# Gate times up made wholly on GpSimd, the quantiser's least step held in PSUM

**Profiler page.** One profiled execution on the slowest core, in us unless ns is written; L12 is line 12 of the kernel. 1 busy time (PEld: TensorE's weight loads), 2 busy tenths in 40 slices (PEclk: granted clock), 3 DMA queues, 4 the chain that ended last, 5 costly groups with the idle time before them and its releaser, 6 DMA issues. The chain is left out here.

```text
span 1915.3 us, 63179 instructions
## 1 busy us (share of the span) xinstructions
PE 1390.9 (73%) x21895; PEld 953.8 (50%) x21896; DVE 1473.2 (77%) x3767; ACT 1199.0 (63%) x3126; POOL 1205.7 (63%) x1248
## 2 busy tenths in 40 slices
PE   3469999798897355455266777766787689998857
PEld 3435555465564244344134444444455466666646
DVE  7877777665564798888489999999995578888848
ACT  8638888656665687888245454555453467777746
POOL 6658777633333887765246666666675477777747
PEclk9999999999999777777589999999999999999969
DMA  8537767789996576665424444444444112222229
GB/s 260 189 121 194 194 190 195 174 186 201 214 219 184 168 195 181 163 165 154 108 63 95 95 95 93 89 89 94 89 82 92 48 48 52 51 53 49 54 75 291
DMA packets 495361, 256.33 MB, mean 134 GB/s; under 512 B 359358, under 2 KB 484865, under 8 KB 494721
## 3 DMA queue, kind: packets, MB, share of 16 engines
q1 hardware_dynamic: 482658, 219.11, 47.2%
q0 software_dynamic: 12576, 35.67, 6.1%
HBM read 79.52 MB, written 73.44 MB: 80 GB/s over the span
## 5 line engine op out<-in xcount | busy, mean ns | idle before, releaser
L213 PE MATMUL ps<-all_late,l_xq_T 128*128 128x352 f16 x1536 | 256.9, 320 | 121.7 <-DVE ffn_h L697 93.3
L213 PEld LDWEIGHTS ps<-all_late,l_xq_T 128*128 (+1 forms) x1536 | 148.5, 100 | 216.3 <-DVE ffn_h L697 113.8
L213 PE MATMUL ps<-l0moe_W,all_xT_all 128*128 128x16 f16 (+2 forms) x1152 | 190.6, 312 | 38.5 <-ACT all_xT_all L889 22.3
L1421 POOL TENSOR_TENSOR all_late<-experts_se,all_mhalf 128x4 f32<-128x4 f32 (+1 forms) x77 | 76.5, 994 | 160.0 <-DVE experts_se L1530 153.8
L608 PE MATMUL ps<-all_late,ffn_hT 128*128 128x256 f16 x1088 | 132.3, 276 | 58.6 <-ACT l_xq_T L655 57.5
L396 ACT ACTIVATE ffn_fq_big<-ps 128x704 bf16<-128x704 f32 x64 | 48.5, 757 | 191.3 <-DVE ps L389 191.3
L754 POOL TENSOR_TENSOR ffn_h<-ffn_th,ffn_up 128x352 f32<-128x352 f32 x64 | 59.6, 931 | 164.7 <-DVE ps L389 164.7
L2274 POOL TENSOR_TENSOR all_late<-ret_pm,all_late 128x512 f16<-128x512 f32 x128 | 145.7, 1160 | 19.3 <-ACT all_late L2180 19.3
L608 PEld LDWEIGHTS ps<-all_late,ffn_hT 128*128 128x128 f16 x1088 | 102.7, 99 | 92.8 <-ACT l_xq_T L655 61.8
L213 PEld LDWEIGHTS ps<-l0moe_W,all_xT_all 128*128 128x128 f16 x1152 | 84.0, 100 | 120.5 <-ACT all_xT_all L889 26.0
L213 PE MATMUL ps<-moe_E,experts_gT 128*128 x864 | 119.1, 279 | 15.8 <-DMA experts_gT<-slots_dram 11.5
(11 more groups left out here) (296 smaller groups left out, 4689.3 us busy)
## 6 DMA issues: line engine op xcount, KB each, us to landing
rows_dram<-all_late SPq DMA_DIRECT2D x72, 256.0 KB, 2.5
ret_v<-ret_vpad SPq DMA_DIRECT2D x256, 64.0 KB
front_xin<-x SPq DMA_DIRECT2D x16, 512.0 KB, 4.3
x_dram<-front_x SPq DMA_DIRECT2D x16, 512.0 KB, 5.0
all_late<-x_dram SPq DMA_DIRECT2D x64, 128.0 KB
z_dram<-all_late SPq DMA_DIRECT2D x64, 128.0 KB
both_zin<-z_dram SPq DMA_DIRECT2D x16, 512.0 KB, 4.5
both_xin<-x SPq DMA_DIRECT2D x16, 512.0 KB, 4.1
```

The source lines that it names most:

```text
L213: mm = pe.matmul(out, lhs[a], rhs[b], start=first and n == 0, stop=last and n == 2, skip_group_check=True)
L1421: pool.tensor_tensor(rows[:, n % 4, which, :, 0], se[:, u, which], power[:, which], ALU.pow).then_inc(s_time, 1)
```

**Starting point.**

| | value |
|---|---|
| times of 3 runs | 1914.02, 1916.29, 1916.92 us (median 1916.29) |
| the profiled execution | 1917.14 us, span 1915.3 us |
| busy over the span | PE 73%, PE weight load 50%, DVE 77%, ACT 63%, POOL 63% |
| first and last gate/up matmul of the phase | 955.5 us, 1456.4 us |
| first statistics, last output activation of the phase | 936.8 us, 1487.3 us |

**Reference program.**

```python
def fp4_quant_dequant(x):                     # blocks of 16 along the last dim
    scale = jnp.max(jnp.abs(xb), axis=-1, keepdims=True) / 6.0
    scale = jnp.maximum(scale, jnp.float32(1e-12))
    xn = xb / scale
    idx = jnp.searchsorted(_MID, jnp.abs(xn))
    q = _GRID[idx] * jnp.sign(xn) * scale
...
def _L1_ffn_ref(x, w_gate, w_up, w_down):     # 256 -> 704 -> 256
    gate = fp4_linear(x, w_gate)
    y = fp4_linear(x, w_up)
    h = jax.nn.silu(gate) * y
    return fp4_linear(h, w_down)
...
xn = _layernorm(x, axis=-1)                   # (x - m) / sqrt(v + 1e-5)
g = _silu(_L1_ffn_ref(xn, ...))
```

**Change tried.** The second half of up is now copied by ScalarE too, into a third buffer of `up`, and both halves are multiplied on GpSimd. The gate/up matmuls of a half wait for ScalarE's Silu and copy of the tile before. The addition of epsilon and the negation of the mean move from VectorE to GpSimd. The least step 1e-12 becomes a tensor in PSUM, and the step is made with scalar_tensor_tensor. GpSimd's value product moves ahead of the gate product in its order.

```diff
+class QuantLeast(Quant):
     def dve_step(self, dve, t):
         u = t.slot
         dve.wait_ge(self.am, done(t))
+        dve.scalar_tensor_tensor(self.step[:, u], self.amax[:, u], 1 / 6, self.least[:, 0:self.blocks + 1],
+                                 ALU.mult, ALU.max).then_inc(self.st, 1)
+class QuantApart(QuantLeast):
+    def dve_step(self, dve, t):
         dve.wait_ge(self.xq, free(t))
-        dve.tensor_scalar(self.step[:, u], self.amax[:, u], 1 / 6, 1e-12, ALU.mult, ALU.max).then_inc(self.st, 1)
+        super().dve_step(dve, t)
...
-        up0 = ph.sb("up0", [P, LAG, half])
+        up = ph.sb("up", [P, LAG + 1, half])
...
-        nq = Quant(ph, "nq", U * D, 1.0, work=[ps[:, 7, :]],
+        nq = QuantLeast(ph, "nq", U * D, 1.0, work=[ps[:, 7, :]],
...
+        least = spare[:, at[-1] + 64:at[-1] + 128]
+        fq.least = nq.least = least
...
# TensorE, project(k)
-                        pe.wait_ge(s_th[0], prev(t))
-                        pe.wait_ge(s_upc, prev(t))
-                    else:
-                        pe.wait_ge(s_h[1], prev(t))
+                    pe.wait_ge(s_th[k], prev(t))
+                    pe.wait_ge(s_upc[k], prev(t))
...
# ScalarE
-            def up_copy(t):
-                act.wait_ge(s_up[0], done(t))
-                act.activation(up0[:, t.slot], upp[0], ACT.Copy, scale=1 / WS).then_inc(s_upc, 1)
+            def up_copy(k):
+                def stage(t):
+                    act.wait_ge(s_up[k], done(t))
+                    act.wait_ge(s_h[k], (free, prev)[k](t))
+                    act.activation(up[:, (t.slot, LAG)[k]], upp[k], ACT.Copy, scale=1 / WS).then_inc(s_upc[k], 1)
+                return stage
...
-            pipeline(act, TILES, [(K, sigmoid(0)), (K, up_copy), (6, even(lambda p: nq.act_magic(act, p))),
-                                  (K + 5, hidden_hi), (K, sigmoid(1)), (K + 8, output), (3, even(normalise)),
+            pipeline(act, TILES, [(K, sigmoid(0)), (K, up_copy(0)), (6, even(lambda p: nq.act_magic(act, p))),
+                                  (K + 5, hidden_hi), (K, sigmoid(1)), (K, up_copy(1)), (K + 8, output), (3, even(normalise)),
...
# VectorE: variance, swish
-                dve.wait_ge(s_mv, done(p))
-                dve.wait_ge(s_shift, free(p))
-                dve.tensor_scalar(away[:, p.slot], mv[:, p.slot, :, 0], -1.0, None, ALU.mult)
-                dve.tensor_scalar(ve[:, p.slot], mv[:, p.slot, :, 1], EPS_LN, None, ALU.add).then_inc(s_ve, 1)
...
-                dve.scalar_tensor_tensor(h[:, u, half:FF], th[:, u, 1], 1 / WS, upp[1],
-                                         ALU.mult, ALU.mult).then_inc(s_h[1], 1)
...
# GpSimd: rsqrt, swish, order
+                pool.tensor_scalar(ve[:, p.slot], mv[:, p.slot, :, 1], EPS_LN, None, ALU.add).then_inc(s_ve, 1)
+                pool.tensor_scalar(away[:, p.slot], mv[:, p.slot, :, 0], -1.0, None, ALU.mult).then_inc(s_away, 1)
...
-                pool.wait_ge(s_upc, done(t))
-                pool.wait_ge(s_th[0], done(t))
-                pool.wait_ge(fq.v, free(t))
-                pool.tensor_tensor(h[:, u, 0:half], th[:, u, 0], up0[:, u], ALU.mult).then_inc(s_h[0], 1)
-            pipeline(pool, TILES, [(K + 1, swish),
+                for k in range(2):
+                    pool.wait_ge(s_upc[k], done(t))
+                    pool.wait_ge(s_th[k], done(t))
+                    pool.wait_ge(fq.v, free(t))
+                    pool.tensor_tensor(h[:, u, k * half:(k + 1) * half], th[:, u, k], up[:, (u, LAG)[k]], ALU.mult).then_inc(s_h[k], 1)
+            pipeline(pool, TILES, [(K + 4, lambda t: fq.pool_value(pool, t)),
+                                   (K + 1, swish),
                                    (2, even(rsqrt)),
-                                   (K + 4, lambda t: fq.pool_value(pool, t)),
```

More of the change, by code:

```diff
@@ L372, in shaped @@
         return v
-class QuantApart(Quant):
+class QuantLeast(Quant):
     def dve_step(self, dve, t):
@@ L542, in phase_norm_ffn @@
             "stats mv ve rstd shift xn hi lo pass")
-        s_up, s_th, s_h = ([ph.sem(f"{n}{k}") for k in range(2)] for n in ("up", "th", "h"))
-        s_upc, s_down, s_g, s_const, s_whi, s_wlo = ph.sems("upc down g const whi wlo")
+        s_up, s_upc, s_th, s_h = ([ph.sem(f"{n}{k}") for k in range(2)] for n in ("up", "upc", "th", "h"))
+        s_down, s_g, s_const, s_whi, s_wlo, s_least, s_away = ph.sems("down g const whi wlo least away")
         s_stage = [ph.sem(f"stage{n}") for n in range(len(jobs))]
@@ L614, in _ @@
         def _(act):
-            prime(act, s_xn, s_hi, *s_th, s_upc, s_g)
+            prime(act, s_xn, s_hi, *s_th, *s_upc, s_g)
             fq.prime_act(act)
@@ L668, in _ @@
         def _(dve):
-            prime(dve, s_stats, s_mv, s_ve, s_h[1])
+            prime(dve, s_stats, s_mv)
             fq.prime_dve(dve)
             nq.prime_dve(dve)
+            dve.memset(least, 1e-12).then_inc(s_least, 1)
+            dve.wait_ge(s_least, 1)
             def statistics(t):
@@ L679, in variance @@
                 dve.wait_ge(s_stats, U * p.n + U + LAG)
+                dve.wait_ge(s_shift, free(p))
                 through(dve, s_pass)
@@ L710, in _ @@
             pipeline(dve, TILES, [(0, statistics),
-                                  (K + 1, swish),
                                   (K + 2, maxima),
@@ L729, in _ @@
         def _(pool):
-            prime(pool, s_rstd, s_shift, s_lo, s_h[0])
+            prime(pool, s_ve, s_away, s_rstd, s_shift, s_lo, *s_h)
             fq.prime_low(pool)
@@ L734, in rsqrt @@
             def rsqrt(p):
+                pool.wait_ge(s_mv, done(p))
+                through(pool, s_pass)
+                pool.tensor_scalar(ve[:, p.slot], mv[:, p.slot, :, 1], EPS_LN, None, ALU.add).then_inc(s_ve, 1)
+                pool.tensor_scalar(away[:, p.slot], mv[:, p.slot, :, 0], -1.0, None, ALU.mult).then_inc(s_away, 1)
                 pool.wait_ge(s_ve, done(p))
@@ L738, in rsqrt @@
                 pool.wait_ge(s_rstd, done(p))
+                pool.wait_ge(s_away, done(p))
                 pool.tensor_tensor(shift[:, p.slot], away[:, p.slot], rstd[:, p.slot], ALU.mult).then_inc(s_shift, 1)
```

**Effect.** Faster: a run takes 3.9% less time than it did.

| | before | after |
|---|---|---|
| median | 1916.06 us | 1840.44 us (1839.25 to 1841.74, 4 runs) |
| profiled span | 1915.3 us | 1839.7 us |
| ratio | | 0.9607, 95% interval 0.9590 to 0.9624 |

The kernel is 75.6 us faster. That is outside the range of 1854 to 1890 us; the direction was forecast, the size was too small.

What follows compares the result with a forecast made beforehand. VectorE was taken to bound the norm and feed-forward phase at 8.2 us a tile, then the TensorE and ScalarE circle at 7.3. 0.9 us on some 52 tiles, 44 us net, gave 1872 us, 8 in 10 between 1854 and 1890.

Steps and rivals of the forecast that it cites:

- What bound the kernel before: Norm and feed-forward phase: VectorE, 92% busy, bounds it at 16.4 us per pair of tiles, 8.2 us a tile.
- its step: VectorE's 45-element operation, 0.91 us; expected about 0.2 with an operand in PSUM, 2 x 0.7 less per pair.
- its negation: VectorE's two-element negation of the mean, 1.11 us per pair of tiles, taken off VectorE by the change.
- How far VectorE and GpSimd would go: Per pair of tiles, VectorE falls to 11.6 us, 5.8 a tile; GpSimd comes to 13.2 us, 6.6 a tile.
- the circle of TensorE and ScalarE: Down product waits for output activation, behind the second half in ScalarE's order; binds after at 7.2 us, taken as 7.3.
- even tiles: Tiles where ScalarE does two more operations first, a little over the circle's 7.2 us; 7.3 taken.
- The count of tiles: A gain of 0.9 us on some 52 tiles of the norm and feed-forward phase, 47 us.
- what was taken off it: First tiles, at clock 0.81, gain less; last ones nothing or lose a little: 47 us becomes 44 net.
- The strongest way to the other side: GpSimd's strict order and ScalarE's second copy waiting on one buffer stretch a tile to 8.3 us: 1922 us; no separate chance.

**Why the prediction had the direction right and the size wrong.**

**What bound the kernel before: right.** The prediction said that VectorE's length set 8.2 us per tile, and that its step (0.91 us for 45 elements) and its negation (1.11 us for two) were short work drawn out while GpSimd ran. With the least value moved to PSUM alone, the step fell by 0.71 us to 0.20, the tile by 0.70 us to 7.52, and the kernel took 1881.65 instead of 1916.15 us. From 1060 to 1360 us of the kernel before, every one of these instructions, 37 steps and 18 negations, ended within 0.05 us of a GpSimd instruction's end. With the least value in SBUF instead of PSUM in the kernel after, the new form of the step waited too, up to 1.15 us. The Trainium skill, SBUF — State Buffer, section SBUF: two separate sides, says that VectorE and GpSimd share a port pair that one of them holds for a whole instruction, and that a VectorE instruction with two SBUF inputs takes part in this against a GpSimd instruction that reads SBUF. The traces agree: 0.35 us on average with the second input in SBUF, 0.19 with it in PSUM.

**How far VectorE and GpSimd would go: right.** VectorE was to need 5.8 us per tile and is busy for 85% of 6.86 us, 5.8. GpSimd was to need 6.6 and is busy for 94%, 6.4.

**What would bind after: right in kind, mis-sized; this is the step that failed.** The prediction named the circle of TensorE and ScalarE: down product, gate and up products, Silu, the new copy of the second half of up, output activation, and back to the next down product. It put the circle at 7.2 us, then at 7.3, as ScalarE does two more operations first on even tiles. It measured 6.86. The sum added whole durations of rows (2.0 + 1.95 + 1.95 + 0.46 + 0.47 + 0.38), but in the rows most of these start before the recorded end of the one ahead: the copy 0.35 us behind Silu's start, which lasts 0.48. From start to start the products took 1.86 and 3.93 us instead of 5.9, and ScalarE's three steps with the handover 1.16 instead of 1.31. The trace of before held the circle without the copy, measured: its last gate and up tiles, with no norm work, took 6.44 us each (1450.82 - 1444.38). With the 0.36 us that a copy adds from start to start, that is 6.80, which is what the last such tiles take after. The even tiles were not late by much: one tile of each pair took 6.85 to 6.93 us, the other 6.82 or 6.83.

**The count of tiles: held, but not what was taken off it.** The gain per tile was multiplied by 52 tiles, and 3 us were taken off for the first tiles, at a lower clock, and for the last. With the measured 1.37 us per tile instead of 0.9, 52 tiles give 71.2 us, and the phase's last output activation came 70.8 us earlier. So of the 31.6 us between the forecast of 1872 and the 1840.44 measured, some 24 are the size of the circle and some 3 what was taken off. The first tiles did not gain less: the first output activation came 9.55 us earlier, although the granted clock was 0.86 from 950 to 1000 us. That part hangs on the product's move: with the move alone the first output activation started at 1010.1 us, in the two kernels that left the product split at 1019.7 and 1020.2. The remaining 4.8 us lie behind the phase (below).

**The strongest way to the other side: not seen.** As a risk, the prediction had GpSimd's strict order, with one buffer between it and ScalarE's second copy, stretch the tile to 8.3 us. The kernel after shows no wait of that copy for GpSimd. With the output activation moved ahead of that copy the kernel took 1825.34 us and a tile 6.69. Only there did the copy begin to wait for that buffer, 11.1 us over 200 us. The wait is real, but it lies below 6.86 us.

**The main cause.** Per pair of tiles VectorE's order held 2.4 us of waiting for GpSimd inside three short instructions: 2 x 0.71 us in the two steps and 1.11 - 0.16 = 0.95 us in the negation, where 0.16 is what the addition of the same shape took. It held 1.0 us of gate product and 1.1 us of idle time ahead of the steps besides. The change takes all of it off, so that the tile falls from VectorE's 8.22 us to the 6.86 us of the circle. Neither half does that alone. With the least value and the variance moved but the product split, the kernel took 1863.06 us and a tile 7.17 us: in every second tile VectorE waited for GpSimd's last product of the hidden quantiser, which stood behind its gate product, and that had waited for VectorE. With the product moved alone it took 1872.49 us: 18 of 34 tiles already ran at 6.82 to 6.93 us, but in the others the waits inside VectorE's short instructions piled up, TensorE stood up to 4.0 us, and its granted clock fell to 0.50. All together took 1840.44 us.

**What stays open.** Behind the phase 4.8 us fell out, nearly all of it in the retention phase, whose code is the same. Its projections ran from 1492.0 to 1813.2 us before, 321.2 us, and 316.6 us after. In its steady part every third group of projections took 5.2 instead of 5.5 us at the same granted clock of 1.00. It was 321.3 and 320.6 us in the two runs that left the product split, and 314.9 to 317.7 us in the four that moved it. What ties one to the other wasn't tried. Nor was the move of the product run without the value product's earlier place in GpSimd's order, so how the gain parts between these two is open.

**What to carry to other kernels.**

When engines hand work round in a circle, measure the circle from start to start in a stretch of the trace where nothing else binds, such as the last tiles, and add to it what the change inserts. Here that gives 6.80 us, and the sum of whole durations 7.2, against 6.86 measured. A short VectorE instruction that takes as long as its GpSimd neighbour and ends with it was a wait here. Its constant, read as a second input from PSUM, took the wait away; the same constant in SBUF did not. Taking work off the longest engine is worth its full length only down to the next circle. Waits that are left on that engine can cost more than their mean, where they fall together and TensorE's clock follows.

**What was not expected of the hardware.**

- With the product moved alone, a stand of TensorE of 4.01 us was followed by a granted clock of 0.50, and the next products took 3.81 instead of 2.03 us and 4.70 instead of 3.74. That was 2.7 of the 5.4 us that the two tiles were late, so it made VectorE's waits about twice as dear. With the waits gone the clock stayed at 1.00 from 1100 to 1300 us.
- The waits inside do not grow with GpSimd's busy share. They depend on which GpSimd instruction VectorE's falls beside, and where in it. With GpSimd 65% busy the tensor_scalar step took 0.91 us on average, with 80% busy only 0.42 us. A step with both inputs in SBUF took 0.21 us beside GpSimd's inverse square root of 128x2 elements, with 0.67 us of that still to run.
- GpSimd negates or adds to 128x2 elements in 0.22 us; VectorE had spent 1.11 us on the negation, nearly all of it waiting.
